# The second expert stage: every block's weights and bias fetched by DMA in place of VectorE copies

### What does this kernel compute?

```python
x = x + 0.5 * _L1_ffn_ref(_layernorm(x), Wg, W1, b1, W2, b2)      # first expert stage
x = x + _L1_attn_ref(_layernorm(x), P_q, P_k, P_v, P_o)
x = x + 0.5 * _L1_ffn_ref(_layernorm(x), Wg, W1, b1, W2, b2)      # second expert stage

def _L1_ffn_ref(x, Wg, W1, b1, W2, b2):
    logits = xt @ Wg
    gates = softmax(logits)                     # top two: idx1, idx2, gate1, gate2
    ...
    xe = xe.at[idx1, pos1].add(xt * keep1)      # tokens sorted by expert
    xe = xe.at[idx2, pos2].add(xt * keep2)
    h = gelu(einsum('ecd,edf->ecf', xe, W1) + b1, approximate=False)
    ye = einsum('ecf,efd->ecd', h, W2) + b2
    return ye[idx1, pos1] * (w1 * keep1) + ye[idx2, pos2] * (w2 * keep2)
```

### What does the change do?

Weights (512 KB up, 512 KB down for a block) and bias come by transfers that SyncE issues from SBUF to SBUF, in one loop with the loads of rows; VectorE's copies of them go from this stage. Rows of blocks get five more places (11 in all), in memory that is free before the sort has ended. The last block's norm takes its square root by iteration, most of it on GpSimd.

```diff
-XSLOTS, YSLOTS = 6, 4
+XSLOTS, YSLOTS, APART = 6, 4, 5
...
+    BY_DMA = SPARSE
...
+        x_apart = w32[:, 3, 0:APART * XT * ROW].rearrange("p (a t w) -> p a t w", a=APART, t=XT)
+        ROOMS = (APART if before["weave"] else 0) + XSLOTS
...
-        UPS_BEFORE = {0: 5, 2: 7, 5: NB}
-        TURN_AT, WEIGHTS_AT = -1, -3
+        UPS_BEFORE = {APART: NB}
+        by_dma = BY_DMA if woven else 0
+        TURN_AT = -1
...
-            for b in range(SPARSE):
+            def rows_in(b):
...
-                if b >= XSLOTS:
-                    sp.wait_ge(y_sent[(b - XSLOTS) % YSLOTS], sent_through(b - XSLOTS))
+                if b >= ROOMS:
+                    sp.wait_ge(y_sent[(b - ROOMS) % YSLOTS], sent_through(b - ROOMS))
...
+            def expert(b):
+                return sp.value_load(expert_of[0:1, b + 1:b + 2], min_val=0, max_val=E1 - 1)
+            def up_in(b, e):
+                if b >= 2:
+                    sp.wait_ge(S["up_done"], (b - 1) * Q)
+                else:
+                    sp.wait_ge(before["up_done"], (4 + 2 * b) * NF2)
+                sp.dma_start(w_now[:, b % 2, 0:2].bitcast(F32), m_up[:, :, bass.ds(e * F1, F1)].bitcast(F32)).then_inc(S["up_in"][b % 2], 16)
+                if b >= YSLOTS:
+                    sp.wait_ge(S["oT_ready"], b - YSLOTS + 1)
+                sp.dma_start(bias_now[:, b % YSLOTS, :], bias_of[:, bass.ds(e, 1), :].rearrange("p a q -> p (a q)")
+                             ).then_inc(S["up_in"][b % 2], 16)
+            def dn_in(b, e):
+                if b >= 2:
+                    sp.wait_ge(S["dn_done"], (b - 1) * Q)
+                else:
+                    sp.wait_ge(before["up_done"], (4 + 4 * b) * NF2)
+                sp.dma_start(w_now[:, b % 2, 2:4].bitcast(F32), m_dn[:, :, bass.ds(e * F1, F1)].bitcast(F32)).then_inc(S["dn_in"][b % 2], 16)
+            rows_in(0)
+            for b in range(SPARSE):
+                if b < by_dma:
+                    up_in(b, expert(b))
+                if 1 <= b <= by_dma:
+                    dn_in(b - 1, expert(b - 1))
+                if there(b + 1):
+                    rows_in(b + 1)
+            if by_dma == SPARSE:
+                dn_in(SPARSE - 1, expert(SPARSE - 1))
...
                 if j == 0:
                     pe.wait_ge(S["xl_done"], b + 1)
-                    pe.wait_ge(S["w_up"], b + 1)
+                    if b < by_dma:
+                        pe.wait_ge(S["up_in"][b % 2], 32 * (b // 2 + 1))
...
-                    pe.wait_ge(S["w_dn"], b + 1)
+                    if b < by_dma:
+                        pe.wait_ge(S["dn_in"][b % 2], 16 * (b // 2 + 1))
...
                     next_low(b + 1)
-                    up_weights(b + 1, now_is[b + 1])
-                if j == 1 and there(b):
+                    if b + 1 >= by_dma:
+                        up_weights(b + 1, now_is[b + 1])
+                if j == 1 and there(b) and b >= by_dma:
                     down_weights(b, now_is[b])
...
+    ROUND, ROUNDS = 4, 3
+    def refine(pool, k, n, S):
+        v, y, z = var[:], rs[:], rt[:]
...
+        elif n % ROUND == 0:
+            last = pool.tensor_tensor(z, y, y, ALU.mult)
+        elif n % ROUND == 1:
+            last = pool.tensor_tensor(z, z, v, ALU.mult)
+        elif n % ROUND == 2:
+            last = pool.tensor_scalar(z, z, -0.5, 1.5, ALU.mult, ALU.add)
+        elif n < ROUND * ROUNDS - 1:
+            last = pool.tensor_tensor(y, y, z, ALU.mult)
```

More of the change, by code:

```diff
@@ L991, in scale_logits @@
     def scale_logits(dve, S):
-        dve.wait_ge(S["step"], NORMS * NB)
+        if S["weave"]:
+            dve.wait_ge(S["step"], NORMS * (NB - 1) + ALONE)
+            dve.wait_ge(S["scaled"], NB)
+        else:
+            dve.wait_ge(S["step"], NORMS * NB)
         dve.tensor_tensor(L, L, kept_rs[:].unsqueeze(2).to_broadcast([P, NT, E1]), ALU.mult).then_inc(S["logits_scaled"], 1)
@@ L1415, in sort_sems @@
         if not first:
-            names = ("ranked", "list_turned")
+            names = ("ranked", "list_turned", "refined")
             S.update({n: sem(f"{ph}_{n}") for n in names})
@@ L1694, in scalar @@
                     for k in blocks_at(i, j, ROOT):
-                        deviation(act, k, S)
+                        if not (woven and k == NB - 1):
+                            deviation(act, k, S)
                     for k in blocks_at(i, j, EVAC):
@@ L1790, in vector @@
                         for k in blocks_at(i, j, NORM[n]):
-                            measure_step(dve, k, n, S)
+                            if woven and k == NB - 1:
+                                measure_alone(dve, k, n, S)
+                            else:
+                                measure_step(dve, k, n, S)
                     before_last = (i - NB + 1) * nf + j
@@ L1815, in between, with refine_between @@
                     moe_low_down(pool, M, k + 1)
+            def refine_between(k, m):
+                if k == NB - 2 and m >= REFINED_FROM:
+                    for n in range(3 * (m - REFINED_FROM), min(3 * (m - REFINED_FROM + 1), ROUND * ROUNDS + 2)):
+                        refine(pool, NB - 1, n, S)
+            REFINED_FROM = 3
             if first:
@@ L1823, in gpsimd @@
             for k in range(NB):
-                send_rows(pool, k, S, paced, between if first else None)
+                send_rows(pool, k, S, paced, between if first else refine_between)
                 if k == 0:
@@ L1843, in build, with measure_alone @@
     NORMS = 8
+    ALONE = 5
+    def measure_alone(dve, k, n, S):
+        if n < 3:
+            measure_step(dve, k, n, S)
+            return
+        if n >= ALONE:
+            return
+        wait_past(dve, S["step"], NORMS * k + n)
+        y, z = rs[:], rt[:]
+        if n == 3:
+            last = dve.tensor_scalar(z.bitcast(I32), var[:].bitcast(I32), 1, None, ALU.logical_shift_right)
+        else:
+            last = dve.tensor_scalar(y.bitcast(I32), z.bitcast(I32), -1.0, float(MAGIC), ALU.mult, ALU.add)
+        last.then_inc(S["step"], 1)
+    ROUND, ROUNDS = 4, 3
+    def refine(pool, k, n, S):
+        v, y, z = var[:], rs[:], rt[:]
+        four = blk(k, BT)
+        if n == 0:
+            pool.wait_ge(S["step"], NORMS * k + ALONE)
+        else:
+            pool.wait_ge(S["refined"], n)
+        if n == ROUND * ROUNDS:
+            last = pool.tensor_tensor(z, mv[:, :, 0], kept_rs[:, four], ALU.mult)
+        elif n > ROUND * ROUNDS:
+            pool.tensor_scalar(kept_nb[:, four], z, -1.0, None, ALU.mult).then_inc(S["scaled"], 1)
+            return
+        elif n % ROUND == 0:
[6 more added lines that the diff above has]
+            last = pool.tensor_tensor(y, y, z, ALU.mult)
+        else:
+            last = pool.tensor_tensor(kept_rs[:, four], y, z, ALU.mult)
+        last.then_inc(S["refined"], 1)
     def measure_step(dve, k, n, S):
@@ L2450, in experts_sems @@
         S["x_load"] = [sem(f"{ph}_x_load{a}") for a in range(2)]
+        S["up_in"] = [sem(f"{ph}_up_in{a}") for a in range(2)]
+        S["dn_in"] = [sem(f"{ph}_dn_in{a}") for a in range(2)]
         S["y_sent"] = answers_sems(ph)
@@ L2469, in moe_experts, with room @@
         x_in = xl[:, 4 * XB:4 * XB + XSLOTS * XT * ROW].bitcast(F32).rearrange("p (a t w) -> p a t w", a=XSLOTS, t=XT)
+        x_apart = w32[:, 3, 0:APART * XT * ROW].rearrange("p (a t w) -> p a t w", a=APART, t=XT)
+        ROOMS = (APART if before["weave"] else 0) + XSLOTS
+        def room(b):
+            k = b % ROOMS - (ROOMS - XSLOTS)
+            return x_in[:, k] if k >= 0 else x_apart[:, k + APART]
         y_flat = [ed[:].rearrange("p a t d -> p (a t d)"), row[:].rearrange("p s c w -> p (s c w)")]
@@ L2523, in sync @@
                     sp.wait_ge(S["xt_done"], b - 1)
-                if b >= XSLOTS:
-                    sp.wait_ge(y_sent[(b - XSLOTS) % YSLOTS], sent_through(b - XSLOTS))
+                if b >= ROOMS:
+                    sp.wait_ge(y_sent[(b - ROOMS) % YSLOTS], sent_through(b - ROOMS))
                 first = sp.value_load(row_at[0:1, b + 1:b + 2], min_val=0, max_val=ROWS - XB)
-                sp.dma_start(x_in[:, b % XSLOTS], rows[bass.ds(first, XB), :].rearrange("(t p) w -> p t w", p=P)
+                sp.dma_start(room(b), rows[bass.ds(first, XB), :].rearrange("(t p) w -> p t w", p=P)
                              ).then_inc(x_load[b % 2], 16)
+            def expert(b):
[3 more added lines that the diff above has]
+                    sp.wait_ge(S["up_done"], (b - 1) * Q)
+                else:
+                    sp.wait_ge(before["up_done"], (4 + 2 * b) * NF2)
[7 more added lines that the diff above has]
+                    sp.wait_ge(S["dn_done"], (b - 1) * Q)
+                else:
+                    sp.wait_ge(before["up_done"], (4 + 4 * b) * NF2)
[10 more added lines that the diff above has]
+                dn_in(SPARSE - 1, expert(SPARSE - 1))
         def tensor(pe, place=None):
@@ L2539, in turn @@
                 for t in range(XT):
```

(27 more changed lines are left out.)

### What did one profiled run look like?

One profiled execution on the slowest core, in us unless ns is written; L12 is line 12 of the kernel. 1 busy time (PEld: TensorE's weight loads), 2 busy tenths in 40 slices (PEclk: granted clock), 3 DMA queues, 4 the chain that ended last, 5 costly groups with the idle time before them and its releaser, 6 DMA issues.

```text
span 1623.8 us, 28240 instructions
## 1 busy us (share of the span) xinstructions
PE 1432.5 (88%) x8282; PEld 1098.1 (68%) x8284; DVE 1358.7 (84%) x3934; ACT 1046.5 (64%) x2325; POOL 853.7 (53%) x687
## 2 busy tenths in 40 slices
PE   4999998897999995999639999999999899979991
PEld 4877876654666663999626766676766666668990
DVE  7799998666777776888779999999999868878887
ACT  7544442365434334899668999999999922368991
POOL 5766662210143434477646666666666405566762
PEclk9999999999999996999869999999999999989996
DMA  9992001000011113222199900000000001122215
GB/s 194 181 182 39 1 1 35 1 1 1 14 38 42 33 45 89 59 77 74 44 210 179 179 2 1 2 1 1 1 1 1 1 6 37 53 60 74 78 51 156
DMA packets 156245, 91.08 MB, mean 56 GB/s; under 512 B 19541, under 2 KB 150950, under 8 KB 156096
## 3 DMA queue, kind: packets, MB, share of 16 engines
q1 hardware_dynamic: 142208, 70.33, 23.0%
q0 software_dynamic: 9664, 16.89, 3.2%
q10 hardware_dynamic: 4224, 2.10, 0.4%
HBM read 31.74 MB, written 60.53 MB: 57 GB/s over the span
## 4 chain that ended last, share of the span: by engine, by line
PE 69%; DVE 12%; ACT 9%; issue 5%; DMA 3%; POOL 2%; SPq 0%; DVEq 0%; POOLq 0%; ACTq 0%
PE psum L1566 9%; PE psum L3143 8%; PE psum L3168 5%; PE psum L705 5%; ACT psum L3249 5%; PE psum L706 4%; PE psum L707 4%; DVE psum L3269 2%; PE psum L3121 2%; PE psum L2567 2%; PE psum L2569 2%; PE psum L2555 2%; PE psum L2557 2%; PE psum L2556 2%; PE psum L2568 2%
## 5 line engine op out<-in xcount | busy, mean ns | idle before, releaser
L3249 ACT ACTIVATE psum<-psum,gate 128x128 f32<-128x128 f32 (+7 forms) x512 | 369.3, 731 | 33.6 <-DVE gate L3269 31.9
L3269 DVE CUSTOM_DVE_ANT_0 psum<-psum,cmask 128x128 f32<-128x128 f32 (+7 forms) x512 | 370.8, 789 | 13.1 <-PE psum L3143 11.7
L705 PE MATMUL psum<-xl,wreg 128*128 128x512 f32 x320 | 174.2, 544 | 2.7 <-ACT psum L3249 1.5
L1566 PE MATMUL psum<-raw_all,w 128*128 128x512 f32 x336 | 171.6, 592 | 2.3 <-DVE raw_all L1728 2.3
L2757 POOL DMA_INDIRECT answers<-ed,xl x90 | 105.5, 1172 | 64.9 <-DVE ed L2701 44.0
L706 PE MATMUL psum<-xh,wreg 128*128 128x512 f32 x320 | 126.8, 396 | 0.0
L707 PE MATMUL psum<-xh,wreg 128*128 128x512 f32 x320 | 126.7, 396 | 0.0
L3143 PE MATMUL psum<-hh,hl 64*128 64x384 f32 (+3 forms) x768 | 114.5, 374 | 12.6 <-ACT psum L3249 12.6
L3143 PE MATMUL psum<-spare_sets_room 64*128 64x384 f32 (+3 forms) x768 | 114.1, 369 | 12.1 <-ACT psum L3249 12.1
L2757 POOL DMA_INDIRECT answers<-row,xl x84 | 97.7, 1163 | 43.2 <-DVE row L2701 23.7
L1726 DVE SCALAR_TENSOR_TENSOR raw_all<-psum,hg 128x512 f32<-128x512 f32 x128 | 88.0, 689 | 33.7 <-PE psum L707 31.8
(11 more groups left out here) (495 smaller groups left out, 4198.0 us busy)
## 6 DMA issues: line engine op xcount, KB each, us to landing
rows<-blank SPq DMA_DIRECT2D x146, 258.0 KB, 7.5
xl<-rows SPq DMA_DIRECT2D x58, 193.5 KB, 2.6
raw_all<-answers SPq DMA_DIRECT2D x32, 256.0 KB, 4.2
w<-in_L_ffn_W_dram SPq DMA_DIRECT2D x16, 256.0 KB, 2.9
x<-in_L_attn_x_dram SPq DMA_DIRECT2D x4, 512.0 KB, 6.2
out_dram<-x ACTq DMA_DIRECT2D x8, 256.0 KB, 4.1
answers<-ed,xl POOLq DMA_INDIRECT x90, 2.5
answers<-row,xl POOLq DMA_INDIRECT x84, 2.5
```

Of the source, the lines that this page charges most:

```text
L705: pe.matmul(dst, wh, xl[:, blk(i)], start=start, stop=False)
L1566: pe.matmul(bank(B_OUT[i % 2]), col(dn, j), hidden[:, n % HID, :], start=(j == 0), stop=(j == nf - 1)).then_inc(S["dn_done"], 1)
L3249: return act.activation(src, src, ACT.Exp, bias=kept_at(arg, u, q, a), scale=-1.0, accum_out=kept_at(esum, u, q, a))
L3269: return dve.tensor_tensor_reduce(src, src, mask, 1.0, 3e38, ALU.add, ALU.min, kept_at(arg, u, q, a))
```

### What were the times without the change?

| | before |
|---|---|
| median of 3 runs | 1627.97 us (1624.41 to 1631.14) |
| the profiled execution, its span | 1625.54 us, 1623.8 us |
| busy over the span: PE, DVE, ACT, POOL | 88%, 84%, 64%, 53% |
| last products of the second expert stage | about 1586 us |
| DMA traffic | 91.08 MB in 156245 packets, mean 56 GB/s |

### Did it help?

Change in run time: +1.2%.

The kernel became 1.2% slower: 1645.39 us (median of 4 runs, 1643.16 to 1647.42) against 1626.19 us, a ratio of 1.0118, 95% interval 1.0097 to 1.0140. The difference of the medians is 19.2 us. The profiled execution took 1647.42 us, its span 1645.6 us.

What follows compares the result with a forecast made beforehand. It took TensorE to bound the settled stage at 5.0 us a block and the change to make it 6.8 us: 22 blocks losing 1.8 us each, 40 us, less 4 gained, 1628 + 36 = 1664 us, range 1625 to 1710.

Steps and rivals of the forecast that it cites:

- TensorE's products set the pace once the stage has settled: Second expert stage, 1490 to 1510 us: TensorE busy all the time, a block taking 5.0 us.
- VectorE's copies there cost nothing: Settled second expert stage: VectorE fills 17.8 of 20 us and is not last; removing 1.8 us a block helps first blocks alone.
- weights cannot run ahead: Second expert stage: two weight buffers, with the next rows behind both halves in one queue, make a step take 6.8 us.
- The round: Second expert stage, from asking for weights to landed rows: 5.0 us of transfers, 1.6 fixed, 0.2 register reads, 6.8 us.
- fixed delay: Transfers of each block in the second expert stage: 2.6 us to land less 1.0, so 1.6 us.
- SyncE's term: SyncE's register reads for each block in the second expert stage, put at 0.2 us.
- The packets: Each block's transfers in the second expert stage: weights 3.1 us, rows 1.0, bias 0.3, answers 0.6, together 5.0 us.
- A step holds the whole round: Second expert stage: each block takes 6.8 us, so the 22 blocks after the first seven lose 1.8 us each, 40 us.
- A gain of 4 us at the start: First blocks of the second expert stage: VectorE's copies gone, early row loads and norm steps on GpSimd save 4 us.
- The strongest way to the other side: Second expert stage: transfers overlap and land within 5 us, the start gains 13 us, giving 1615 us; chance of faster 0.15.

### Why was the prediction right in direction and twice too large?

The main cause of the 19 us is SyncE. It serves each block with four issues and three reads in one order, 5.4 us of work for products that take 5.1; and the next block's rows stand last in that order, 4.1 us behind the release of the weights' buffer, so that the first transposes wait for them. With the rows issued a step earlier and one of the reads taken away, and all weights still by DMA, the kernel took 1621.3 us, against 1645.4 as changed and some 1626 before. The first of these edits alone gave 1633.1 us, the second alone 1641.7.

The bytes have a share, as they lengthen SyncE's work: with only the high half of each weight fetched the kernel took 1630.8 us, the read behind the weights' issue 0.54 us in place of 0.86, and 3.4 us in place of 4.1 passed from the release to the rows' issue.

- That TensorE's products set the pace once the stage has settled, and that VectorE's copies there cost nothing: right. With DMA for the first seven blocks alone and VectorE's copies for the other 22 the kernel took 1623.7 us, and TensorE was busy without a gap from 1490 to 1570 us.
- That weights cannot run ahead, with two buffers and the rows behind them in one queue, so that a round from the release of a buffer to the landing of rows sets the pace: right. The chain of waits shows it, with 19.7 us of transposes waiting for rows and none for weights.
- The round was put at 6.8 us and measured 6.95 (1467.15 to 1474.10), but of other parts. It was summed as 5.0 us of packets, 1.6 of fixed delay and 0.2 for SyncE's reads. It was 4.06 us of SyncE's issues (1.8), reads (1.2) and the gaps between, and 2.9 until the rows had landed, with the weights' transfers overlapped. SyncE's term was too small by a factor of twenty, its issues put at nothing; the packets did not stand on the path as a sum. That the two totals agree is luck.
- The packets were put at 5.0 us a block, a DMA system as full as the block is long. With the two edits on SyncE, at 5.08 us a block and with all bytes, the engines were 0.87 busy: 0.87 x 5.08 = 4.4 us. So the transfers fit under the products, and a prediction that took bandwidth for the reason could not have seen that two small edits on SyncE win the time back.
- "A step holds the whole round" (every block takes as long as one round) was the step that failed and doubled the loss: 22 x 1.8 = 40 us. A step begins with the transposes of the block behind it. The round begins when the step's up products end, 4.9 us later (1462.27 to 1467.15), and ends at the transposes that open the step after next. So 4.9 + 6.95 = 11.8 us pass for two blocks in this round, 6.1 a block over the stage, not 6.8. The loss from block 6 to 28 was 19.3 us.
- A gain of 4 us at the start, the norm steps on GpSimd included: it did not come, as blocks 0 to 6 took 44.9 us against 44.7. The weights' copies gone and the earlier loads of the first rows, both parts of the change, were worth 5 us together, but the steps of the last block's norm, placed between GpSimd's sends of about 1 us, gave it back: ScalarE waited 10.1 us for them and TensorE 9.2. With the norm alone put back the start took 39.7 us and the kernel 1641.0.
- The strongest way to the other side had the transfers land within 5 us, the start gain 13 us and the time at 1615: the transfers were indeed quick enough, the start gained nothing, and the kernel was slower all the same.

The Trainium skill's page "DMA: Bandwidth & Descriptors" fits a transfer on GpSimd's path, in the section "Anatomy of one DMA — SWDGE (gpsimd) path", as about 2.0 us and the bytes at 436 GB/s; by estimate 512 KB are then 3.2 us. This case's transfers go by SyncE's queue, and in the changed kernel they agree: the 512 KB of down weights landed after 3.2 us (median). With the two edits on SyncE, at 281 GB/s, they took 3.8 us.

### What carries over to other kernels?

Before copies are moved from a busy engine to DMA, count the issuing engine's own time for one round of the loop: issues, reads of run-time indices, the gaps between them. What stands last in its order pays for all of it; and when a round spans two buffers, find where it begins and where it ends before its length is charged to one step. A load that needs no released buffer belongs ahead of those that do.

### What was not expected of the hardware?

- A read of a block's expert number from SBUF into a SyncE register took 0.28 to 0.90 us, median 0.85, while the full weights were moving, and a median of 0.46 with half of their bytes (1490 to 1580 us). In the same stretch of the changed kernel the read of the rows' place, later in SyncE's order, took 0.28 us, so the traffic alone does not set it. The Trainium skill's page "DMA: Bandwidth & Descriptors", section "Latency and other measured facts", states a floor of some 600 ns for `tensor_load`; the medians lie on both sides of it here and the shortest of these reads of the expert's number with the full weights was 275 ns, so the measurement decides.
- The issue of a transfer held SyncE for 0.65 us with 512 KB of up weights, 0.50 with 256 KB, 0.52 with 2.5 KB of bias and 0.38 with 193.5 KB of rows: size alone does not set it. Nor is it fixed for one transfer: the down weights' issue took 0.62 us, and 0.85 (median) where the rows went earlier and one read was gone.
